# Seven of 37 unread TensorE products left out of a fused vision tower's token loop

### Which function is being tuned?

```python
h = layernorm_affine(conv_patch16(concat(x, *shift4(x))) + conv_b) @ dense_w + dense_b
n = layernorm(h)
q, k, v = n @ wq.T + bq, n @ wk.T + bk, n @ wv.T + bv            # 8 heads of 16
scores = einsum('bihd,bjhd->bhij', q, k) / sqrt(16) * decay
h = h + silu(n @ wg.T + bg) * einsum('bhij,bjhd->bihd', scores, v)
f = layernorm(h)
top, idx = top_k(sigmoid(f @ gate_w.T), 2)                       # 64 experts
routed = sum_k weight_k * (silu(f @ w1[idx_k]) * (f @ w3[idx_k])) @ w2[idx_k]
out = h + routed + (silu(f @ sw1) * (f @ sw3)) @ sw2
```

### What does the change do?

The product in the first place of a pass (n = 0, ahead of `attend`) is left out for i from 11 to 16, and so is the one ahead of the scores at i = 16. The product in the second place (n = 1) stays in every pass, all three stay from pass 17 on, and the twelve behind the loop stay. The wait for the last evacuation of the convolution bank now stands with the first product that remains.

```diff
             def idle_product(i, n):
 
-                if i == NT - TG - 1 and n == 0:
+                if i == NT - TG - 1:
                     pe.wait_ge(yT_ready, NG)
                 nc.tensor.matmul(CONV[:, 0:2 * P], W[:, 0], W[:, 1:3], start=True, stop=True)
...
                 g, j = (i + 1) // TG + 1, 2 * ((i + 1) % TG) + n
                 if g >= NG:
-                    return idle_product(i, n)
+                    if n == 1 or i > NT:
+                        idle_product(i, n)
+                    return
                 if i == 0:
                     conv(g, n)
                 conv(g, j)
...
-                if i >= NT:
+                if i > NT:
                     idle_product(i, 2)
                 if 0 <= i - 2 < NT:
                     scores(i - 2)
```

### What does the profiler show before the change?

How to read it: one execution, slowest core, us unless ns; L and a number is a source line. 1 busy time by engine, 2 the same in 40 slices (tenths; PEclk the granted TensorE clock), 3 DMA queues, 4 the chain that set the end, 5 groups by cost and what they waited for, 6 DMA issues and landing times.

```text
span 247.9 us, 4621 instructions
## 1 busy us (share of the span) xinstructions
PE 173.9 (70%) x1492; PEld 121.6 (49%) x1492; DVE 125.9 (51%) x459; ACT 88.9 (36%) x261; POOL 96.3 (39%) x129
## 2 busy tenths in 40 slices
PE   0978999989888877879876999999965552301000
PEld 0334566666555555647544788888853331101000
DVE  2425445766666666665555726777762220000096
ACT  2002666666565666555421035555511100000000
POOL 4003221244544444444456402333105777775000
PEclk9999999999999999998995699999999996555555
DMA  6999999999998333200000186896361111111023
GB/s 252 371 307 312 278 349 420 416 399 367 315 304 253 109 93 104 92 25 21 24 21 21 46 261 193 277 289 194 97 179 57 54 52 49 52 53 56 1 66 103
DMA packets 29357, 42.96 MB, mean 173 GB/s; under 512 B 2896, under 2 KB 21520, under 8 KB 28048
## 3 DMA queue, kind: packets, MB, share of 16 engines
q1 hardware_dynamic: 26320, 35.27, 43.6%
q0 software_dynamic: 3008, 7.34, 9.3%
HBM read 24.45 MB, written 18.15 MB: 172 GB/s over the span
## 4 chain that ended last, share of the span: by engine, by line
PE 55%; DVE 12%; another core or an unknown queue 11%; issue 11%; DMA 5%; ACT 3%; SPq 1%; POOL 1%; DVEq 0%; POOLq 0%; ACTq 0%
PE scores L491 11%; PE conv_counts L426 7%; PE conv_counts L548 6%; PE bank L601 6%; DMA WE<-we 5%; PE scores L480 4%; PE bank L593 3%; DVE h L1031 3%; PE bank L466 2%; PE scores L614 2%; PE conv_counts L614 2%; PE bank L458 2%; DVE go L853 1%; PE bank L514 1%
## 5 line engine op out<-in xcount | busy, mean ns | idle before, releaser
L1086 POOL DMA_INDIRECT expert_rows<-xrow,slots x32 | 32.1, 1004 | 19.1 <-POOL RS L1074 10.7
L1114 POOL DMA_INDIRECT X<-expert_rows,slots x32 | 30.3, 948 | 21.0 <-DMA expert_rows<-ys 11.6
L426 PE MATMUL conv_counts<-X,W 128*128 128x512 f32 x48 | 26.7, 658 | 8.1 <-DVE W L803 6.5
L712 ACT ACTIVATE qm<-bank,bqm,C 128x128 f32<-128x128 f32 x64 | 24.1, 458 | 5.2 <-PE bank L459 5.2
L548 PE MATMUL conv_counts<-W 128*128 128x256 f32 x74 | 24.8, 452 | 0.0
L1073 POOL TENSOR_TENSOR VE<-MV,EPS 128x3 f32<-128x3 f32 x20 | 3.9, 197 | 47.2 <-issue 20.3
L995 DVE TENSOR_TENSOR hT<-bank,gs 64x256 f32<-64x256 f32 x34 | 14.5, 427 | 12.9 <-ACT gs L772 12.5
L491 PEld LDWEIGHTS scores<-vg,ST 64*64 64x64 f32 x512 | 16.2, 134 | 9.3 <-issue 9.3
L1102 POOL DMA_DIRECT2D expert_rows<-ys x12 | 9.1, 760 | 26.6 <-DVE ys L1009 26.6
L530 PE MATMUL conv_counts<-SQ,shT 128*128 128x128 f32 x32 | 6.7, 341 | 17.5 <-DVE shT L915 9.4
L853 DVE TENSOR_TENSOR go<-scores,vg 128x128 f32<-128x128 f32 x16 | 4.7, 292 | 28.0 <-PE scores L491 24.1
(11 more groups left out here) (131 smaller groups left out, 362.8 us busy)
## 6 DMA issues: line engine op xcount, KB each, us to landing
expert_rows<-EW SPq DMA_DIRECT2D x16, 512.0 KB, 9.6
X<-xp SPq DMA_DIRECT2D x12, 512.0 KB, 7.6
xb<-expert_rows SPq DMA_DIRECT2D x16, 256.0 KB, 3.8
expert_rows<-ys POOLq DMA_DIRECT2D x12, 256.0 KB, 3.1
expert_rows<-EW SPq DMA_DIRECT2D x2, 1024.0 KB
EW<-w SPq DMA_DIRECT2D x4, 512.0 KB
EW<-wp SPq DMA_DIRECT2D x3, 640.0 KB, 6.7
XE<-xe SPq DMA_DIRECT2D x4, 384.0 KB, 10.2
```

The costliest lines, as they stand in the source:

```text
L426: mm = nc.tensor.matmul(CONV[:, :], w, x, start=(j == 0), stop=(j == NCH + 1))
L712: nc.scalar.activation(qm[:, t % 2, m], QK[:, 0:P], ACT.Identity, bias=bqm[:, m:m + 1], scale=head[:, m:m + 1])
L1086: pool.indirect_dma_start(buf, bass.IndirectOffsetOnAxis(ap=slots[:, k, t:t + 1], axis=0), xrow[:, t % XR], None).then_inc(sent[t % XR], 16)
L1114: pool.indirect_dma_start(pr[:, t, k], None, buf, bass.IndirectOffsetOnAxis(ap=slots[:, k, t:t + 1], axis=0)).then_inc(pr_in[t], 16)
```

### How long did it take before?

| | |
|---|---|
| median of three runs | 247.27 us (246.33 to 248.93) |
| the profiled execution's own time | 249.75 us |
| its span in the trace | 247.9 us |
| mean granted TensorE clock | 0.888 |
| TensorE busy | 173.9 us, 70% of the span |
| VectorE, ScalarE, GpSimd busy | 125.9, 88.9, 96.3 us |
| unread products: matmul records | 74, two for each product, between 81.3 and 145.3 us |

### What did the forecast say?

The prediction took each pass to run mostly over TensorE in program order. Six products at 0.43 us (2.6 us) plus 0.2 for the seventh gave 2.8 us, of which 1.6 was counted: 245.7 us, range 244.0 to 249.0.

### What happened to the run time?

The kernel now needs 1.1% more time.

| | before | changed |
|---|---|---|
| median | 248.43 us (246.27 to 249.87, 14 runs) | 250.8 us (249.41 to 253.06, 14 runs) |
| ratio to before | 1 | 1.0106, 95% interval 1.007 to 1.0142 |
| span of the profiled execution | 247.9 us | 250.8 us |
| mean granted TensorE clock | 0.888 | 0.869 |

A forecast was written before the change was run, and what follows sets the result against it.

The forecast's parts named there:

- each product ahead of the value products: Unread TensorE product directly ahead of the value products, index 11 to 16: 0.43 us per pass, 2.6 us for six.
- The 2.54 us put down to the value products: In a pass, value products follow the unread product without a gap and release the gating 2.54 us later.
- a pass with less TensorE work and a lower clock: Pass without embedding, clock 0.88 over part: gatings 6.32 us apart, so something besides TensorE's work paces part of it.
- the gain from 2.8 to 1.6 us: Over the loop's changed passes, about half to two thirds of the 2.8 us sum was counted: 1.6 us.
- The rival that came true: Sparser passes lower TensorE's clock earlier and longer; kernel ends near 250.5 us; chance 0.18 for slower by over 1%.
- five passes at 0.7 us each: The clock rival's size: each of five passes gains about 0.7 us of TensorE time instead of losing 0.43.

### Why was the prediction wrong?

1. *The main cause.* The seven unread products kept TensorE's clock up. Without them the granted clock fell to 0.57 and 0.55, close to the lower of its two levels (1.2 of 2.4 GHz), over two of the spacings from one pass's gating product (VectorE) to the next, which grew from 6.41 to 7.13 us and from 6.24 to 7.61 us. That is 2.1 us of the 2.9 us between the two profiled spans; the medians are 250.8 and 248.43 us. With all seven products put back in another place of the pass, ahead of the scores, where TensorE waits for the gating product anyway, the kernel took 0.9976 times the time of before (interval 0.9921 to 1.003), against 1.0106 (1.007 to 1.0142) without them. So the products, not their place, made the difference. Of the Trainium skill, "TensorE: Matmul & The Clock Gate", section "A second HAM failure mode: psum-queue depth-cycling", tells of a kernel whose frequent short idle times between groups of matmuls made the clock swing between its two levels. The trace agrees: in the changed kernel TensorE idled for 1.49 and 1.63 us ahead of the scores in the two passes before the first fall, and with the five products of index 11 to 15 alone left out, one spacing ran at 0.50 and a later one at 1.00.

2. *The step that failed.* The prediction took each product ahead of the value products as 0.43 us of the chain, 2.6 us for six, because the chain of waits shows them end to end with the value products, and those with the gating product. Its measured worth was nothing: at full clock the gating products stayed 6.4 us apart. The sum that gave the forecast had no term for the clock either, which was kept as a rival alone. The 2.54 us put down to the value products were mostly a wait in disguise: TensorE's own records in the kernel before give them 1.11 us and have the next product start 1.59 us ahead of the gating. With twelve of GpSimd's row scatters left out these products took 1.16 us, the spacing fell from 6.42 to 5.15 us, and only then did leaving out the unread products shorten it, to 4.7 us. With the scatters, the gating started 0.5 to 0.6 us after the second scatter of the pass had ended, in both kernels, wherever the clock stood at 1.00. A pass was thus paced by a loop of gating, VectorE's statistics, GpSimd's inverse root and two scatters, and gating again, with TensorE beside it.

3. *The hint that was read too weakly.* The prediction did see that a pass with less TensorE work and a lower clock kept its 6.32 us, and concluded that something else paced part of a pass. It cut the gain from 2.8 to 1.6 us for that, by judgement and not by a row. (The 0.88 it gave for the clock is a mean that takes in time ahead of this spacing; over the spacing itself it was 0.73.) A pace that did not depend on TensorE at all fitted the same rows, and then the gain is zero and only the clock's side is left.

4. *The rival that came true.* A sparser TensorE with an earlier and longer fall of its clock was named, at 250.5 us, and given a chance of 0.18. The time is nearly that, but not by five passes at 0.7 us each: two spacings lost 0.7 and 1.4 us, and the rest of the span came behind the loop, where the expert stage waited for its rows and started at a low clock. The direction and the cause were right; that the total came so near is partly luck. How much of that last part belongs to the change and how much varies from run to run is open.

5. *What stays open.* In the run with the two products of index 16 put back the second long spacing was gone from the trace, but its time (1.0055, interval 0.9997 to 1.0113) is too uncertain to share the loss out between the early products and these two; no run leaves out the one ahead of the scores alone. That execution lost 1.1 us in the loop and still had a span of 247.6 us against 247.9, so how much of a loss in the loop reaches the end varies with what happens behind it. What brings the clock down in one pass and not in another is open too: with the seven products moved it fell once behind an idle time of 1.06 us. Why the gating follows the end of a scatter, though no semaphore joins the two, wasn't settled either; only that the pace goes when the scatters go, and leaving them out takes away their data traffic along with GpSimd's work.

### What carries over to other kernels?

Before pricing an instruction by its place in a chain, look whether the interval keeps its length when the work in it changes; if two passes with different work or a different clock are equally long, another engine's loop may set the pace, and an instruction of that engine that ends at a fixed distance each time points to it. Compare, too, what a chain of waits puts down to an instruction with the engine's own records of it: here 2.54 us against 1.11. Work on an engine that is off the critical path is then free, and unread products there can be worth more than they cost: here they held TensorE's clock in passes that could not absorb a slow one. If such a product must not lengthen TensorE's chain, put it where the engine waits: moved ahead of the scores, the products did what they had done before.

### What was not expected of the hardware?

In this kernel two readers of TensorE's results, on two engines, start late beside GpSimd's indirect scatters. In passes 12 and 13 of the kernel before, VectorE's gating and ScalarE's square of the next tile both started 0.6 to 0.7 us after the second scatter's end. Pass 12 (ScalarE):

```profile
90.85 0.28 ACT L669 ACTIVATE ysq<-bank 128x128 f32<-128x128 f32 x1 [0.71 <-PE bank L437]
```

TensorE's records have this tile's matmuls begin at 89.52 and last 0.39 us, so a start near 89.9 would have been possible, but for ScalarE's own work until 90.14. With the scatters of these passes left out, the gating's idle time fell from 1.68 to 0.41 us and the square followed ScalarE's own work without a wait:

```profile
93.86 0.31 ACT L670 ACTIVATE ysq<-bank 128x128 f32<-128x128 f32 x1
```

The profile names TensorE, or "remote", as what ended the waits beside the scatters, and never GpSimd. What holds the readers back is not shown.
